# Making the attention lists of all tiles at once, behind one run of gathers

**Profiler page.** The page is one execution under the profiler, slowest core; times in us unless marked ns, Lnnn a source line. Parts: engine busy times, 40 slices in busy tenths (PEclk is TensorE's granted clock), DMA queues, the critical chain, the costliest instruction groups (busy, mean ns, idle before and its releaser), DMA issues. The chain is left out here.

```text
span 4527.9 us, 38043 instructions
## 1 busy us (share of the span) xinstructions
PE 798.3 (18%) x8458; PEld 598.1 (13%) x8458; DVE 2542.9 (56%) x4082; ACT 679.1 (15%) x2172; POOL 2630.0 (58%) x2790
## 2 busy tenths in 40 slices
PE   0676677424000000000420000000041000000002
PEld 0555555312000000000310000000031000000002
DVE  5988851243566666666456666666643444444443
ACT  2222240002111111111321111111131000011111
POOL 2000002234777777777377777777737777777774
PEclk9877788666555555555765555555565555555555
DMA  3132267511344444444134444444412222222220
GB/s 76 72 123 97 97 254 227 215 54 37 107 108 109 108 109 108 109 108 109 45 106 108 109 108 109 109 109 109 109 38 55 56 56 57 56 57 57 56 57 23
DMA packets 200332, 431.85 MB, mean 95 GB/s; under 512 B 121161, under 2 KB 123404, under 8 KB 195431
## 3 DMA queue, kind: packets, MB, share of 16 engines
q0 software_dynamic: 116112, 298.64, 25.1%
q1 hardware_dynamic: 15672, 127.31, 7.4%
q10 hardware_dynamic: 68400, 3.89, 1.0%
HBM read 371.60 MB, written 58.48 MB: 95 GB/s over the span
## 5 line engine op out<-in xcount | busy, mean ns | idle before, releaser
L489 POOL DMA_INDIRECT rows_all<-gat_tab,ell x2484 | 2348.3, 945 | 763.0 <-issue 601.8
L1654 DVE TENSOR_TENSOR banks<-rows_all,banks 128x1848 f32<-128x1848 f32 (+3 forms) x384 | 723.8, 1885 | 287.0 <-ACT banks L832 287.0
L1658 DVE TENSOR_REDUCE acc<-banks 128x1848 f32 (+3 forms) x384 | 722.0, 1880 | 53.0
L1055 PE MATMUL banks<-ident,x_st 128*128 128x128 f32 x260 | 56.0, 300 | 3119.4 <-PEq L121 3119.3
L1642 DVE TENSOR_TENSOR score<-rows_all,acc 128x48 f32<-128x48 f32 (+1 forms) x384 | 93.0, 242 | 908.2 <-DMA rows_all<-gat_tab,ell 855.1
L1055 PEld LDWEIGHTS banks<-ident,x_st 128*128 128x128 f32 x260 | 43.3, 209 | 3123.3 <-issue 3123.3
L801 ACT ACTIVATE rows_all<-acc 128x264 f32 (+1 forms) x387 | 149.8, 387 | 1591.0 <-ACTq L121 1591.0
L489 POOL DMA_INDIRECT edges<-sw_d,edge_pick x28 | 32.3, 1154 | 410.0 <-POOLq L121 398.0
L798 ACT ACTIVATE lrel<-acc 128x8 f32 x387 | 80.7, 209 | 1159.5 <-ACTq L121 1159.5
L913 PE MATMUL banks<-rows_all 128*128 128x52 bf16 x4992 | 190.8, 204 | 149.0 <-PEq L121 144.9
L913 PEld LDWEIGHTS banks<-rows_all 128*128 128x128 bf16 x4992 | 180.0, 109 | 174.1 <-issue 172.6
(11 more groups left out here) (310 smaller groups left out, 1888.0 us busy)
## 6 DMA issues: line engine op xcount, KB each, us to landing
rows_all<-gat_tab,ell POOLq DMA_INDIRECT x2484, 2.8
x_t<-adj_d SPq DMA_DIRECT2D x11, 3328.0 KB, 11.4
y_t<-adj_d SPq DMA_DIRECT2D x11, 3328.0 KB
adj_d<-x_t SPq DMA_DIRECT2D x7, 3328.0 KB, 10.2
adj_d<-y_t SPq DMA_DIRECT2D x6, 3328.0 KB, 10.3
ell<-short_d ACTq DMA_DIRECT2D x204, 4.0 KB
ell<-long_d ACTq DMA_DIRECT2D x184, 4.0 KB
acc<-key_d SPq DMA_DIRECT2D x1, 1664.0 KB, 6.3
```

The costliest lines, as they stand in the source:

```text
L489: return g.indirect_dma_start(out=dst, out_offset=None, in_=table, in_offset=bass.IndirectOffsetOnAxis(ap=idx, axis=0))
L1055: t.matmul(to, x_st[u][:, (b * kout[l] + f) * P:(b * kout[l] + f + 1) * P], ident[:, :], start=True, stop=False)
L1654: made = link.mark(v.tensor_tensor(msg_h[:, every, :, :], row_slots[u][:, every, :, :], exp_ps[:, every, :].unsqueeze(3).to_broadcast([P, ...
L1658: v.tensor_reduce(tile_of(sums, tile), by_slot, AX.X, ALU.add).then_inc(sums_made, 1)
```

**Starting point.**

| | us |
|---|---|
| median of 3 runs | 4531.86 (4529.47 to 4536.91) |
| the profiled execution | 4529.49 |
| its span | 4527.9 |
| POOL busy (share of the span) | 2630.0 (58%) |
| DVE busy | 2542.9 (56%) |
| PE busy | 798.3 (18%) |
| ACT busy | 679.1 (15%) |

**Reference program.**

```python
# part 1: three graph layers on h = relu(layernorm(x)), and the residual: x = x + gnn(h)
msg = h[src] * ew[:, None]
agg = segment_sum(msg, dst)
h = relu((agg + h) @ w1 + b1) @ w2 + b2
# part 2 on relu(layernorm(x)): an embedding of node_vec by sine and cosine, and three attention layers
xw = (x @ W).reshape(n, 8, c)
logits = leaky_relu(al_s[src] + al_d[dst], 0.2)
alpha = exp(logits - segment_max) / segment_sum
out = segment_sum(alpha * xw[src], dst) + bias     # then a second matmul, batch norm, silu
# a last matmul and the residual x = x + ...
```

**Patch.** All tiles' first blocks of edges are picked at once: `picks_i` is a cast of the first edge of each node in the new order, and GpSimd gathers 26 blocks in one run into `pairs_all`, which lies in `rows_all` (free until the attention). At i = 5 VectorE masks all of them and writes all long lists (`long_lists`); at i = 6, 7 and 8 it writes 9, 9 and 8 short lists (`short_list`), which need a register each. GpSimd stores the lists of 18 tiles, waits for x1, gathers it, and stores the other 8 behind that, each store waiting until all before it have landed. A tile with more than one block, of which this data has none, is treated by the old loop behind a test (`longer`), on VectorE and on GpSimd. ScalarE waits for `ell_done` and loads the first chunks after the rows of attention layer 0, and GpSimd's `known_list(0)` stands after the row scatters.

```diff
-LISTED_AT = {i: range(*(t * T // 10 for t in (i - 3, i - 2))) for i in range(3, PAIRS)}
+LISTS_AT = 5
+SHORT_AT = {i: range((i - 6) * 9, min(T, (i - 5) * 9)) for i in (6, 7, 8)}
+STORED_FIRST = 18
...
+        at = T * 2 * BLOCK
+        pairs_all = rows_all[:, 0:at].rearrange("p (t k) -> p t k", t=T)
+        srcv_all = rows_all[:, at:at + T * ROOM].rearrange("p (t k) -> p t k", t=T)
...
@@ gpsimd @@
+            take(pool, picks_ready)
+            for t in range(T):
+                gather(pairs_all[:, t, :], sw_d, picks_i[:, t:t + 1]).then_inc(pairs_gathered, 16)
             take(pool, meta_pool)
...
+            def store_lists(tiles):
+                for t in tiles:
+                    long_start, short_start = starts_of(slice(t, t + 1))
+                    take(pool, lists_ready)
+                    if t:
+                        pool.wait_ge(lists_stored, t * 32)
+                    g.dma_start(long_d[:, bass.ds(long_start, PER_BLOCK), :], long_all_new[:, t, :, :]).then_inc(lists_stored, 16)
+                    g.dma_start(short_d[:, bass.ds(short_start, PER_BLOCK), :], short_all_new[:, t, :, :]).then_inc(lists_stored, 16)
+
+            store_lists(range(STORED_FIRST))
+            pool.wait_ge(x1_stored, 16)
+            for t in range(T):
+                gather(x_res[:, t, :], x1_d, node_i[:, t:t + 1]).then_inc(x_gathered, 16)
+            store_lists(range(STORED_FIRST, T))
...
             short_end = pool.value_load(meta[0:1, 4:5], min_val=0, max_val=CHUNKS - 2 * PER_BLOCK)
-            g.dma_start(short_d[:, bass.ds(short_end + PER_BLOCK, PER_BLOCK), :], ell_new[:, 1, :, :]).then_inc(pads_listed, 16)
+            g.dma_start(short_d[:, bass.ds(short_end + PER_BLOCK, PER_BLOCK), :], short_all_new[:, T - 1, :, :]).then_inc(pads_listed, 16)
+            pool.wait_ge(lists_stored, T * 32)
             pool.wait_ge(pads_listed, 16)
+            longer = pool.value_load(meta[0:1, 5:6], min_val=0, max_val=LIST_BLOCKS)
+            with pool.If(longer > 0):
+                ...                                  (the loop of before)
             pool.sem_inc(ell_done, 1)
...
-            pool.wait_ge(x1_stored, 16)
-            for t in range(T):
-                gather(x_res[:, t, :], x1_d, node_i[:, t:t + 1]).then_inc(x_gathered, 16)
-            known_list(0)
             for l in range(3):
                 store_rows(gat_tab[l], gat_row[l])
                 rows_all_stored(1 + l)
+                if l == 0:
+                    known_list(0)
                 chunk_gathers(l, gat_tab[l], gat_row[l])
@@ scalar: take(act, ell_done), the four register loads, the wrap copy and the first four load_list
   move from ahead of the layers to behind in_steps(act, keep_rows) of layer 0 @@
@@ vector @@
+            def long_lists():
+                src_all = pairs_all.rearrange("p t (e c) -> p t e c", c=2)[:, :, 0:LISTED, 0]
+                tiles = slot_f[:, 0:T].unsqueeze(2).to_broadcast([P, T, PER_BLOCK])
+                link(v.tensor_tensor(valid_all, slot_f[:, 0:LISTED].unsqueeze(1).to_broadcast([P, T, LISTED]),
+                                     recs[:, :, 1:2].to_broadcast([P, T, LISTED]), ALU.is_lt))
+                dve.wait_ge(pairs_gathered, 16 * T)
+                v.memset(srcv_all[:, :, LISTED:], 0.0)
+                link(v.scalar_tensor_tensor(srcv_all[:, :, 0:LISTED], src_all, pad_neg[:, 0:1], valid_all, ALU.add, ALU.mult))
+                v.tensor_scalar(long_all_new[:, :, :, 0:LONG], ..., pad_f[:, 0:1], None, ALU.add)
+                v.tensor_copy(long_all_new[:, :, :, TILE_AT], tiles)
+                v.tensor_copy(short_all_new[:, :, :, SHORT], pad_f[:, :].unsqueeze(2).to_broadcast([P, T, PER_BLOCK]))
+                link(v.tensor_copy(short_all_new[:, :, :, TILE_AT], tiles))
+
+            def short_list(t):
+                short_at = dve.value_load(short_at_i[0:1, t:t + 1], min_val=0, max_val=LISTED)
+                link(v.tensor_scalar(short_all_new[:, t, :, 0:SHORT], srcv_all[:, t, bass.ds(short_at, PER_BLOCK * SHORT)]...,
+                                     pad_f[:, 0:1], None, ALU.add))
+                signal(lists_ready)
...
-                for t in LISTED_AT.get(i, ()):
-                    list_tile(t)
+                if i == LISTS_AT:
+                    long_lists()
+                for t in SHORT_AT.get(i, ()):
+                    short_list(t)
```

More of the change, by code:

```diff
@@ L247, in program @@
         rows = [rows_all[:, u * (LONG + 1) * max(gat_row):(u + 1) * (LONG + 1) * max(gat_row)] for u in range(RING)]
+        at = T * 2 * BLOCK
+        pairs_all = rows_all[:, 0:at].rearrange("p (t k) -> p t k", t=T)
+        srcv_all = rows_all[:, at:at + T * ROOM].rearrange("p (t k) -> p t k", t=T)
+        valid_all = rows_all[:, at + T * ROOM:at + T * (ROOM + LISTED)].rearrange("p (t k) -> p t k", t=T)
+        long_all_new, short_all_new = (rows_all[:, n:n + T * PER_BLOCK * CHUNK].bitcast(I32).rearrange("p (t k c) -> p t k c", t=T, c=CHUNK)
+                                       for n in (at + T * ROOM, 0))
         zero_row, junk_a = rows_all[0:1, 0:NP + 1 + P], rows_all[:, 0:NP]
@@ L330, in program @@
         rows_free = sem("rows_free")
-        pads_listed = sem("pads_listed")
+        pads_listed, picks_ready, pairs_gathered, lists_ready, lists_stored = (
+            sem(n) for n in ("pads_listed", "picks_ready", "pairs_gathered", "lists_ready", "lists_stored"))
         tile_known, state_ready, primed, sums_made, all_summed = (
@@ L582, in pick_blocks @@
                 gather(pair[:, :], sw_d, pick_i[:, 0:1]).then_inc(pair_gathered, 16)
[L584 to L599, removed]
@@ new lines, in _ @@
+            with pool.If(longer > 0):
+                pick_blocks()
+                with pool.Fori(0, T) as t:
+                    blocks = pool.value_load(blocks_i[0:1, bass.ds(t, 1)], min_val=1, max_val=LIST_BLOCKS + 1)
+                    block_start = pool.value_load(block_start_i[0:1, bass.ds(t, 1)], min_val=0, max_val=LIST_BLOCKS + T)
+                    long_start, short_start = starts_of(bass.ds(t, 1))
+                    with pool.Fori(0, blocks) as s:
+                        pick_blocks()
+                        take(pool, ell_ready)
+                        row = nc.s_assert_within(long_start + s * PER_BLOCK, 0, CHUNKS - PER_BLOCK,
+                                                 skip_runtime_bounds_check_because="CHUNKS has room for every tile's last block")
+                        g.dma_start(long_d[:, bass.ds(row, PER_BLOCK), :], ell_new[:, 0, :, :]).then_inc(ell_stored, 16)
+                        g.dma_start(short_d[:, bass.ds(short_start, PER_BLOCK), :], ell_new[:, 1, :, :]).then_inc(ell_stored, 16)
+                        pool.wait_ge(ell_stored, (block_start + s) * 32 + 32)
+                        pool.sem_inc(ticks["pool"], 1)
+                        pool.sem_inc(ell_free_new, 1)
@@ L767, in load_list @@
                               else lists[:, bass.ds(at, 1), :].rearrange("p k c -> p (k c)")).then_inc(ell_landed[u], 16)
[L769 to L776, removed]
             tile_reg = act.alloc_register("next_tile")
@@ L812, in _ @@
                 in_steps(act, keep_rows)
+                if l == 0:
+                    take(act, ell_done)
+                    long_rounds_v, short_rounds_v = (act.value_load(meta[0:1, n:n + 1], min_val=2, max_val=CHUNKS // RING) for n in range(2))
+                    short_first_v = act.value_load(meta[0:1, 2:3], min_val=0, max_val=2 * RING)
+                    long_end = act.value_load(meta[0:1, 3:4], min_val=0, max_val=CHUNKS - 2 * RING)
+                    act.dma_start(long_d[:, bass.ds(long_end, 2 * RING), :], short_d[:, 0:2 * RING, :]).then_inc(ell_wrapped, 16)
+                    act.wait_ge(ell_wrapped, 16)
+                    for u in range(RING):
+                        load_list(u, long_d, u)
                 for f in range(kout[l]):
@@ L1442, in plan_tiles @@
                 v.memset(first_blk[:, T:], 0.0)
-                link(v.tensor_copy(first_blk[:, 0:T], recs[:, :, 0]))
+                v.tensor_copy(first_blk[:, 0:T], recs[:, :, 0])
+                link(v.tensor_scalar(picks_i[:, :], recs[:, :, 0], float(EP), None, ALU.min))
+                signal(picks_ready)
                 take(dve, deg_maxed)
@@ L1465, in plan_tiles @@
                 link(v.tensor_scalar(short_rounds[:, :], short_rounds[:, :], 2.0, None, ALU.max))
-                for n, value in enumerate((long_rounds, short_rounds, short_first, long_all, short_all)):
+                link(v.tensor_scalar(blocks_all[:, :], blocks_all[:, :], float(-T), None, ALU.add))
+                for n, value in enumerate((long_rounds, short_rounds, short_first, long_all, short_all, blocks_all)):
                     last = v.tensor_copy(meta[:, n:n + 1], value[:, :])
                 link(last)
+                signal(meta_pool)
@@ new lines, in long_lists @@
+            def long_lists():
[6 more added lines that the diff above has]
```

(20 more changed lines are left out.)

13 lines of the change are left out of this document (9 added, 4 removed).

**Forecast.** VectorE's list work holding B_free was taken to pace layer 2. Gathers of x1 127 us earlier, less 1 for the tail and 2 for ScalarE: 4529.5 - 124 = 4405.6, stated as 4408 median, own range 4397 to 4425.

**After the run.** Faster: a run takes 2.6% less time than it did.

The changed kernel takes 4415.3 us (median of 8 runs, 4411.0 to 4419.9) against 4531.9 in the same comparison: a ratio of 0.9742, interval 0.9731 to 0.9753, or 117 us less. One of the old kernel's eight executions took 4658.9 us, in a slower state, and is left out of its median. The profiled execution took 4412.4 (span 4410.6). The forecast was 4408 with 4397 to 4425 as its own range.

What follows compares the result with a forecast made beforehand.

Steps and rivals of the forecast that it cites:

- What bounds the kernel: Layer 2: VectorE's list work delays B_free, pacing each tile; freed from it, x1 is ready at 889 instead of 1003.4.
- VectorE's work: Layer 2, i = 5 to 8: wide operations about 8.5 us, short lists 1.3 each, lateness up to 4 covered.
- The run of gathers: 26 edge gathers in layer 2, issued 773 to 806: pairs there at 813 to 818, VectorE's wait up to 5 us, hidden.
- The chain of stores: GpSimd's list stores, 7.1 us a tile under loads, 3.1 free: 18 stores start x1's gathers at 909, 127 us earlier.
- The step: GpSimd's time from one landed store pair to the next pair's issue: taken as 0.7 us, bounds 0.2 to 2.4.
- rival B: GpSimd's list stores: going on to the next pair costs 2.4 us, not 0.7; 33 us more, 4441; chance 0.13.
- Rival A: Start of x1's gathers: x1 itself decides, 18 stores being done by 893; 4392 us; chance 0.20.
- The tail: GpSimd's last 8 tiles and pad store behind x1's gathers end at 974.3, making the first row scatter late by 1 us.
- ScalarE's move: List state, wrap copy and first four lists behind attention layer 0's rows: first attention gather 2 us later (0 to 4).
- The sum: Whole kernel: 127 - 1 - 2 = 124 us less, 4529.5 to 4405.6 for the profiled execution, 4408 as median.

Runs made afterwards that it cites:

- b_lists_last: The kernel before the change, with all 26 list_tile calls moved behind the last result of layer 2: 4590.4 us, ratio 1.013.
- a_short_spread: The changed kernel with 5 short lists behind each of results 6 to 11 instead of 9, 9 and 8 behind 6, 7 and 8: 4415.3 us.
- a_lists_late: The changed kernel with long lists at i = 6 and short ones at i = 7, 8, 9, one pair later each: 4417.4 us.
- a_sp_stores: The changed kernel with all list stores and the pad store issued by SyncE instead of GpSimd, 8 tiles ahead of x1's store: 4395.2 us, ratio 0.9699.
- a_first16: The changed kernel with 16 instead of 18 tiles' lists stored ahead of the gathers of x1: 4412.2 us.
- sp_lists_early: The changed kernel with list stores on SyncE, plus ScalarE's first lists and GpSimd's known_list(0) put back ahead of attention layer 0's rows: 4392.9 us.

**Why the prediction was right, and where it wasn't.**

**What bounds the kernel** was right. Layer 2 was held by the list loop through B_free, as b_lists_last shows, and x1 came at 892.7 where I had 889 (881 to 900).

**VectorE's work.** The long lists took 6.7 us without the wait (8.5 forecast), a short list 1.13 (1.3). That a short list's lateness is covered was wrong: TensorE stood 12.5 us in five waits ahead of the hidden matmul, and results 6 to 9 came 11.1 to 12.0 apart where I had 10.2. By a_short_spread it cost little all the same, as without it TensorE waits for loads instead.

**The run of gathers: the step that failed.** I let them land 6.5 to 12.2 us after issue, like the rec_d scatters of the earlier trace rows, so at 813 to 818, and called them hidden. They landed after 15.5 to 23.4, at 831. The row that I had taken was too far from the case in two ways. The DMA engines were 0.82 busy while the scatters ran and 0.99 while the gathers did:

```profile
676.00:712.00 36.00, 31.17 (x217) 21.65 (x218) 10.30 (x34) 2.57 (x6) 25.23 (x26) 0.88 0.82 321
```

And such a scatter moves 2.5 KB (128 records of 5 numbers), such a gather 64 KB. The first gather of the run already took 16.7, so it isn't only that they queue behind one another. Which share the load, the small store and the size have is not parted; without the small store the last one still took 14.2. VectorE's wait of 14.3 put result 6 at 836.2 and the first list store at 841.5, where I had 829 and 830.5. In a_lists_late, where VectorE doesn't wait between results 5 and 6, result 6 came 24.4 behind the issue of the load of pair 7 (810.76 to 835.13), in the changed kernel 29.6 (806.58 to 836.21). The first store is 11 later than forecast and the chain behind it 1 shorter than forecast, which makes the 10 us by which the gathers of x1 came later than my 909. Of the 11, 3.5 lie between VectorE's first list (done at 838.0) and the store at 841.5; in the other variants with these stores on GpSimd it is 3.2 to 6.1, and the cause is open.

**The chain of stores** was right in mechanism. From the first store to the gathers of x1 I had 78.5, and it was 77.3. The distance is 5.5 to 9.0 under the loads (7.1 forecast) and 3.0 outside (3.1). The step I had bounded between 0.2 and 2.4 and taken as 0.7 came out near 0.6, which ends rival B. Rival A had x1 decide; x1 had landed 22 us before its gathers, and a_sp_stores shows what it would have been.

GpSimd's direct stores beside tensor_scalar steps of the sine took 1.48, 1.94 and 1.91 us in place of 0.54. The Trainium skill (SBUF — State Buffer, Who interferes with whom) says that VectorE and GpSimd block each other while VectorE runs in a mode with two ports, which tensor_scalar can enter; the trace agrees:

```profile
871.44 1.95 DVE L1570 TENSOR_SCALAR acc<-acc,quarter 128x3328 f32<-128x3328 f32 x1
872.04 1.48 POOL L603 DMA_DIRECT2D long_d<-rows_all  x1 [6.82 <-DMA short_d<-rows_all]
873.43 1.89 DVE L1571 TENSOR_SCALAR acc<-acc 128x3328 f32<-128x3328 f32 x1
873.51 1.94 POOL L604 DMA_DIRECT2D short_d<-rows_all  x1
877.19 1.90 DVE L1573 TENSOR_SCALAR acc<-acc 128x3328 f32<-128x3328 f32 x1
877.30 1.91 POOL L603 DMA_DIRECT2D long_d<-rows_all  x1 [1.85 <-DMA short_d<-rows_all]
...
884.40 3.62 DVE L1576 SCALAR_TENSOR_TENSOR acc<-acc 128x3328 f32<-128x3328 f32 x1
884.61 0.54 POOL L603 DMA_DIRECT2D long_d<-rows_all  x1 [1.86 <-DMA short_d<-rows_all]
```

In the last pair of rows an operation with two SBUF inputs did not hold a direct store, while such operations held indirect gathers (and the first part of the 4.77 above). The Trainium skill (the same section) says that a VectorE instruction with two SBUF inputs contends with a GpSimd instruction that reads SBUF and not with one that only writes it; the rows agree if a gather counts as the first kind and a direct store as the second. I had allowed two microseconds for these holds. Five stores were held ahead of the gathers of x1 (the others took 1.22 at 893.6 and 1.94 at 894.8), 5.8 us in all. That the sum still came out within 1 is in part luck: I had counted 18.4 distances where 17 lie between 18 stores, and 2 us for traffic.

A store pair of the changed kernel landed after 1.8 us outside the loads and after up to 7.7 under them. By the fit of the Trainium skill (DMA: Bandwidth & Descriptors, Anatomy of one DMA — SWDGE (gpsimd) path) the estimate for 36 KB is 2.1 in both; the trace agrees with it outside the loads alone.

**The tail** was late by 0 where I took 1; a_first16 shows that it was full to one tile. **ScalarE's move** cost 2.1 (2 forecast), and sp_lists_early gives 2.0 back in the trace.

**The sum.** The gathers of x1 were 9.8 later than forecast, the tail 1 better, the attention and what follows 2.2 shorter: 4405.6 + 9.8 - 1 - 2.2 = 4412.2, and the execution took 4412.4.

**What to carry to other kernels.**

If an engine gives back a buffer and then does other work before it takes the next result, that work is in the loop of whoever waits for the buffer; with the work in one place or spread thin, the loop runs at its own pace. A chain of small transfers, each waiting for the one before, costs its landing times, so ask which queue it stands in, who else needs that queue, and how full the DMA engines are at that moment rather than on average. When something is moved off one path, look what it now runs beside: here moving the sine's step made x1 5.6 us earlier and its gathers 5.2 us longer. And when a landing time is taken from another row, it should be one of the same size under the same load.

**What the hardware showed that I had not expected.**

A run of 26 gathers of 64 KB, issued every 1.25 us with DMA 0.99 busy, lands 15.5 to 23.4 us after issue, though the single ones of the old kernel took 2.5 to 9.2, the longest while DMA was 0.86 busy (783 to 800). With a store of 3328 elements of 4 bytes the engines are 0.98 busy at 105 GB/s, against 0.81 at 303 without it, and layer 2 ends some 8 us later. A tile's two list stores, each pair waiting for the last, cost SyncE 2.5 us and GpSimd 3.0.
